# Heads' sums turned by VectorE's 32x32 blocks instead of TensorE's transposes, with a new order of steps

**Profile.** One profiled execution on the slowest core, in us unless ns is written; L12 is line 12 of the kernel. 1 busy time (PEld: TensorE's weight loads), 2 busy tenths in 40 slices (PEclk: granted clock), 3 DMA queues, 4 the chain that ended last, 5 costly groups with the idle time before them and its releaser, 6 DMA issues.

```text
span 651.9 us, 14038 instructions
## 1 busy us (share of the span) xinstructions
PE 611.8 (94%) x5568; PEld 527.4 (81%) x5568; DVE 481.1 (74%) x935; ACT 267.9 (41%) x432; POOL 200.5 (31%) x244
## 2 busy tenths in 40 slices
PE   1878989999999999999999999999999999998977
PEld 0455547989889888989888988889898989887977
DVE  6776647876877888787879797878878796863442
ACT  2230345452444445354444345444534444444412
POOL 1540232332233232323332333323232332333313
PEclk9986779999999999999999999999999999998989
DMA  8133030302122322213040312222221303010000
GB/s 229 44 130 113 10 123 6 113 18 98 37 69 62 98 66 69 81 46 102 9 127 14 107 42 82 66 82 67 71 79 33 115 2 116 17 35 1 18 18 17
DMA packets 44113, 42.86 MB, mean 66 GB/s; under 512 B 4528, under 2 KB 42512, under 8 KB 44048
## 3 DMA queue, kind: packets, MB, share of 16 engines
q1 hardware_dynamic: 44048, 41.96, 20.7%
HBM read 12.32 MB, written 4.19 MB: 25 GB/s over the span
## 4 chain that ended last, share of the span: by engine, by line
PE 77%; DVE 19%; issue 2%; POOL 1%; ACT 0%; DVEq 0%; ACTq 0%; POOLq 0%
PE ring L605 13%; PE ring L606 11%; PE ring L607 11%; PE ring L689 6%; PE pair L657 6%; PE ring L612 5%; DVE M L547 5%; PE ring L614 5%; PE ring L613 5%; PE ring L596 4%; PE pair L681 3%; DVE Z L526 3%; PE pair L633 3%; DVE pair L541 2%; PE ring L696 2%
## 5 line engine op out<-in xcount | busy, mean ns | idle before, releaser
L605 PE MATMUL ring<-YT,WGUh 128*128 128x256 f32 x512 | 153.4, 300 | 0.1
L547 DVE TENSOR_REDUCE M<-pair 128x2 f32<-128x288 f32 (+1 forms) x256 | 134.7, 570 | 15.4 <-PE pair L666 11.7
L606 PE MATMUL ring<-YT,WGUh 128*128 128x256 f32 x512 | 144.9, 283 | 0.0
L607 PE MATMUL ring<-YT,WGUl 128*128 128x256 f32 x512 | 144.5, 282 | 0.0
L452 ACT ACTIVATE P<-pair 128x800 f32<-128x800 f32 x128 | 107.1, 838 | 87.5 <-PE pair L681 87.4
L410 POOL TENSOR_TENSOR IN<-GU,IN 128x512 fp32r<-128x512 f32 x64 | 82.2, 1284 | 161.0 <-ACT IN L415 161.0
L605 PEld LDWEIGHTS ring<-YT,WGUh 128*128 128x128 f32 x512 | 97.1, 190 | 6.8 <-issue 3.6
L606 PEld LDWEIGHTS ring<-YT,WGUh 128*128 128x128 f32 x512 | 97.3, 190 | 0.0
L607 PEld LDWEIGHTS ring<-YT,WGUl 128*128 128x128 f32 x512 | 96.9, 189 | 0.0
L402 POOL TENSOR_SCALAR_AFFINE_SELECT P<-P 128x448 f32<-128x448 f32 x64 | 37.6, 588 | 172.7 <-ACT P L452 172.7
L577 DVE SCALAR_TENSOR_TENSOR GU<-GU,ring 128x512 f32<-128x512 f32 x64 | 44.0, 688 | 61.1 <-ACT GU L473 61.0
(11 more groups left out here) (79 smaller groups left out, 1115.1 us busy)
## 6 DMA issues: line engine op xcount, KB each, us to landing
QM<-QK SPq DMA_DIRECT2D x96, 128.0 KB, 2.1
KS<-QK SPq DMA_DIRECT2D x96, 128.0 KB, 2.1
X<-x SPq DMA_DIRECT2D x32, 256.0 KB, 2.9
out<-X SPq DMA_DIRECT2D x16, 256.0 KB, 2.2
OVER<-over SPq DMA_DIRECT2D x4, 256.0 KB, 9.1
TAP<-points SPq DMA_DIRECT2D x4, 192.0 KB, 7.3
POWER<-powers SPq DMA_DIRECT2D x4, 192.0 KB, 7.6
P<-wqk SPq DMA_DIRECT2D x1, 512.0 KB, 5.5
```

The lines of the kernel that those rows point to most:

```text
L547: i = nc.vector.tensor_reduce(out=M[:, t % 2, it, :].rearrange("p (a k) -> p a k", a=2)[:, :, n], in_=pr[:, :, cols], axis=AX.X, op=ALU.ma ...
L605: mm(o, wh[:, kb, c], act[:, 0, kb, :], start=j == 0 and kb == 0, stop=False, skip_group_check=True)
L606: mm(o, wh[:, kb, c], act[:, 1, kb, :], start=False, stop=False, skip_group_check=True)
L607: i = mm(o, wl[:, kb, c], act[:, 0, kb, :], start=False, stop=False, skip_group_check=True)
```

**Timings so far.**

| | us |
|---|---|
| median of 3 runs | 655.34 (653.92 to 655.53) |
| the profiled execution | 653.66 |
| its span | 651.9 |
| TensorE busy (PE) | 611.8 (94%) |
| VectorE busy (DVE) | 481.1 (74%) |
| ScalarE busy (ACT) | 267.9 (41%) |
| GpSimd busy (POOL) | 200.5 (31%) |
| chain that ended last: PE / DVE / issue / POOL | 77% / 19% / 2% / 1% |

**Reference program.**

```python
def _L0_attn_ref(x, wq, wk, wv, wo):            # x is (16, 256, 256), 16 heads of 16
    q = (x @ wq.T).reshape(b, s, N_HEADS, HEAD_DIM)      # k and v likewise
    scores = jnp.einsum('bihd,bjhd->bhij', q, k) * scale
    mask = idx[None, :] - idx[:, None] > WINDOW // 2     # j - i > 16 is left out
    scores = jnp.where(mask[None, None, :, :], -jnp.inf, scores)
    attn = jax.nn.softmax(scores, axis=-1)
    out = jnp.einsum('bhij,bjhd->bihd', attn, v).reshape(b, s, d)
    return out @ wo.T

def _L0_ffn_ref(hidden_states, gate_cp, up_cp, down_cp):
    gate_w = spline_reconstruct(gate_cp, INTER, HIDDEN)  # Catmull-Rom, 1024 x 256 weights
    up_w = spline_reconstruct(up_cp, INTER, HIDDEN)      # from 2033 control points each
    down_w = spline_reconstruct(down_cp, HIDDEN, INTER)
    inter = jax.nn.silu(gate) * up                       # gate, up: hidden @ weights
    return jnp.einsum('bsi,hi->bsh', inter, down_w)

x = x + _L0_attn_ref(_layernorm(x), wq, wk, wv, wo)
x = x + _L0_ffn_ref(_layernorm(x), gate_cp, up_cp, down_cp)
```

**Patch.** The heads' sums (av) were copied by ScalarE to SBUF, turned by TensorE (ot: eight transposes a turn), divided by VectorE out of PSUM, turned back by TensorE (on: four transposes), and split into high and low out of PSUM. Now VectorE turns each group in blocks of 32x32 on its way out of PSUM (av, 128x256, four a turn), divides in SBUF (ot), and turns the result back, again in blocks of 32x32 (128x256, two a turn); ScalarE and VectorE take high and low from SBUF (on). The rows of `wo` are permuted on the host to fit. TensorE and the ring have no steps ot and on any more. mb does not wait for TensorE's on any more. The two matmuls of a spline chunk have banks of their own in the ring (wj, ws), in place of a pair of banks shared with s1 and sc; several waits on the weights' parts are finer, some waits are new; and `PERIOD` and all offsets are others.

```diff
-PERIOD = 33.072
+PERIOD = 39.245
...
-TURN = [("x", 0, 1, 1, -105.34, 0), ("la", 0, 1, 1, -95.48, 0), ("lb", 0, 1, 1, -79.59, 0),
-             ("zt", 0, 1, 1, -76.63, 0), ("qk", 0, 2, 1, -73.4, 5.337),
-             ("ld", 0, 2, 1, -67.98, 5.504), ("s1", 0, 8, 1, -56.63, 2.968),
...
-             ("sc", 0, 8, 1, -23.54, 2.968), ("av", 0, 4, 1, -16.84, 7.028),
-             ("ot", 0, 2, 1, 7.19, 1.368), ("on", 0, 1, 1, 10.91, 0), ("wo", 0, 1, 1, 13.21, 0),
...
+TURN = [("x", 0, 1, 1, -53.66, 0), ("la", 0, 1, 1, -34.06, 0), ("lb", 0, 1, 1, -29.23, 0),
+             ("zt", 0, 1, 1, -13.23, 0), ("qk", 0, 2, 1, -8.02, 24.811),
+             ("ld", 0, 2, 1, -7.56, 17.71), ("s1", 0, 8, 1, 16.39, 3.098), ("mt", 0, 1, 1, 41.57, 0),
+             ("v", 0, 1, 1, 50.31, 0), ("sc", 0, 8, 1, 55.65, 3.098), ("av", 0, 4, 1, 64.77, 5.875),
+             ("xr", 0, 1, 1, 70.45, 0), ("ot", 0, 2, 1, 79.75, 2.705), ("on", 0, 1, 1, 84.46, 0),
...
-RING = ("zt", "qk", "v", "mt", "av", "ot", "on", "wo", "z2", "ga", "up", "dn")
-PAIRS = ("s1", "sc", "ws")
+RING = ("wj", "ws", "zt", "qk", "v", "mt", "av", "wo", "z2", "ga", "up", "dn")
+PAIRS = ("s1", "sc")
...
# ScalarE
-                elif what == "av":
-                    act.wait_ge(av_made, nth("av", t, n))
-                    if n == 0 and t:
-                        act.wait_ge(ot_made, nth("ot", t - 1, 1))
-                    copy(OT[:, n, :], bank(what, t, n)[:, 0:S]).then_inc(av_done, 1)
                 elif what == "on":
-                    act.wait_ge(on_made, nth("on", t, 0))
+                    act.wait_ge(ot_turned, nth("ot", t, 1))
...
-                    copy(OTT[:, 0, :, :], halves(bank(what, t, n)[:])).then_inc(on_high, 1)
+                    copy(OTT[:, 0, :, :], OT[t % 2][:, 0:KB, :]).then_inc(on_high, 1)
# VectorE
                 elif what == "ws":
-                    dve.wait_ge(ws_made, n + 1)
+                    dve.wait_ge(wj_made, n + 1)
...
-                    if what == "mb":
-                        dve.wait_ge(on_made, nth("on", t, 0))
...
+                elif what == "av":
+                    dve.wait_ge(av_made, nth("av", t, n))
+                    if n < KB and t >= 2:
+                        dve.wait_ge(on_high, nth("on", t - 2, 0))
+                    nc.vector.transpose(OT[t % 2][:, n, :], bank(what, t, n)[:, 0:S]).then_inc(av_done, 1)
                 elif what == "ot":
-                    dve.wait_ge(ot_made, nth("ot", t, n))
+                    dve.wait_ge(av_done, nth("av", t, 2 * n + 1))
...
-                    heads = bank(what, t, n)[:].rearrange("p (h c) -> p h c", c=2 * DH)
-                    nc.vector.reciprocal(R[:, n, :], heads[:, :, DH]).then_inc(recip_done, 1)
+                    heads = OT[t % 2][:, 2 * n:2 * n + 2, :].rearrange("p g (b c) -> p g b c", c=2 * DH)
+                    nc.vector.reciprocal(R[:, n, :, :], heads[:, :, :, DH]).then_inc(recip_done, 1)
                     dve.wait_ge(recip_done, nth("ot", t, n))
-                    tt(Z[t % 2][:, n, :].rearrange("p (h c) -> p h c", c=DH), heads[:, :, 0:DH],
-                       R[:, n, :].unsqueeze(2).broadcast_to([128, H, DH]), ALU.mult).then_inc(ot_done, 1)
+                    tt(Z[t % 2][:, n, :].rearrange("p (b g c) -> p g b c", g=2, c=DH), heads[:, :, :, 0:DH],
+                       R[:, n, :, :].unsqueeze(3).broadcast_to([128, 2, S // 32, DH]), ALU.mult).then_inc(ot_done, 1)
+                    dve.wait_ge(ot_done, nth("ot", t, n))
+                    nc.vector.transpose(OT[t % 2][:, n, :], Z[t % 2][:, n, :]).then_inc(ot_turned, 1)
                 elif what == "on":
                     dve.wait_ge(on_high, nth("on", t, 0))
-                    low(OTT[:, 1, :, :], halves(bank(what, t, n)[:]), OTT[:, 0, :, :]).then_inc(on_low, 1)
+                    low(OTT[:, 1, :, :], OT[t % 2][:, 0:KB, :], OTT[:, 0, :, :]).then_inc(on_low, 1)
# TensorE
-                elif what == "ws" and (n % 2 or n >= 8):
...
+                elif what in ("wj", "ws"):
+                    m, j = chunk(n)
+                    part = ("wj", "ws").index(what)
                     pe.wait_ge(rows_loaded, DMA)
...
                 elif what == "qk":
-                    pe.wait_ge(raw_low, 3)
+                    pe.wait_ge(raw_low, 1)
...
-                elif what == "ot":
-                    pe.wait_ge(av_done, nth("av", t, NG - 1))
-                    for g in range(NG):
-                        i = turn_to(bk[:, g * 128:(g + 1) * 128], OT[:, g, n * 128:(n + 1) * 128], ID[:])
-                    i.then_inc(ot_made, 1)
-                elif what == "on":
-                    pe.wait_ge(ot_done, nth("ot", t, 1))
-                    turn_rows(bk, Z[t % 2], on_made)
...
                 elif what in ("ga", "up"):
-                    pe.wait_ge(ws_low, 8)
+                    pe.wait_ge(ws_low, 4 if n < 2 else 8)
```

More of the change, by code:

```diff
@@ L45 @@
 CHUNKS = 3 * NQ // 512
+PIECES = (0, 2, 1, 3)
 def spline_grid():
@@ L87, in spline_tables @@
             over[:, COLUMNS[0]].astype(np.float32))
-PERIOD = 33.072
+PERIOD = 39.245
 def steps(table):
     return [(what, n + by * i, at + gap * i) for what, n, count, by, at, gap in table for i in range(count)]
[L100 to L104, removed]
[26 rows of a table removed]
-TURN = [("x", 0, 1, 1, -105.34, 0), ("la", 0, 1, 1, -95.48, 0), ("lb", 0, 1, 1, -79.59, 0),
[8 rows of a table removed]
+START = [("raw", 0, 1, 1, -593.01, 0), ("tap", 0, 4, 1, -526.75, 66.401), ("split", 0, 1, 1, -500.12, 0),
[3 rows of a table added]
+OWN = {0: [("la", 0, 1, 1, -1778.17, 0), ("lb", 0, 1, 1, -1210.53, 0), ("zt", 0, 1, 1, -559.6, 0),
[38 rows of a table added]
+TURN = [("x", 0, 1, 1, -53.66, 0), ("la", 0, 1, 1, -34.06, 0), ("lb", 0, 1, 1, -29.23, 0),
[8 rows of a table added]
 def steps_of_start():
@@ L146, in steps_of_turn @@
 def steps_of_turn(t):
-    return steps(FIRST_TURNS[t] if t < len(FIRST_TURNS) else TURN)
+    return steps(OWN.get(t, TURN))
 def all_steps():
@@ L193, in places @@
             had[b] = what, t, n
-            free[b] = at["y", t, 0] if what == "dn" else k
+            free[b] = at["y", t, 0] if what == "dn" else at["ws", t, n] if what == "wj" else k
     return bank, before
@@ L235, in build @@
         P = sb("P", [128, 2, 4, SW])
-        OT = sb("OT", [128, NG, S])
-        R = sb("R", [128, TT, H])
+        OT = [sb(f"OT{i}", [128, NG, S]) for i in range(2)]
+        R = sb("R", [128, 2, 2, S // 32])
         MT = sb("MT", [H, S], F32R)
@@ L243, in build @@
             TAP = early.enter_context(nc.sbuf_tensor("TAP", [96, NQ], F32))
+            OVER = early.enter_context(nc.sbuf_tensor("OVER", [128, NQ], F32))
             POWER = early.enter_context(nc.sbuf_tensor("POWER", [96, NQ], F32))
-            OVER = early.enter_context(nc.sbuf_tensor("OVER", [128, NQ], F32))
             W = early.enter_context(nc.sbuf_tensor("W", [128, 4, 512], F32))
@@ L262, in build @@
             "half_filled", "filled", "raw_high", "raw_low", "tapped", "ws_over", "ws_sum", "ws_high", "ws_low"))
[L263 to L266, removed]
+        zt_made, qk_made, v_made, s1_made, mt_made, sc_made, av_made, wo_made, z2_made = map(sem, (
+            "zt_made", "qk_made", "v_made", "s1_made", "mt_made", "sc_made", "av_made", "wo_made", "z2_made"))
+        ga_made, up_made, dn_made, wj_made, ws_made = map(sem, ("ga_made", "up_made", "dn_made", "wj_made", "ws_made"))
         zt_high, qk_high, v_done, exp_done, av_done, on_high, z2_high, tanh_done, in_high = map(sem, (
             "zt_high", "qk_high", "v_done", "exp_done", "av_done", "on_high", "z2_high", "tanh_done", "in_high"))
-        zt_low, qk_low, max_done, mt_done, recip_done, ot_done, on_low, wo_done, z2_low, ga_done, up_done, y_done = map(
-            sem, ("zt_low", "qk_low", "max_done", "mt_done", "recip_done", "ot_done", "on_low", "wo_done", "z2_low",
+        zt_low, qk_low, max_done, mt_done, recip_done, ot_done, ot_turned, on_low, wo_done, z2_low, ga_done, up_done, y_done = map(
+            sem, ("zt_low", "qk_low", "max_done", "mt_done", "recip_done", "ot_done", "ot_turned", "on_low", "wo_done", "z2_low",
                   "ga_done", "up_done", "y_done"))
@@ L285, in emptied @@
                 return max_done, nth("max", t, n)
-            done = {"zt": zt_low, "qk": qk_low, "v": v_done, "mt": mt_done, "av": av_done, "ot": ot_done, "on": on_low,
+            done = {"zt": zt_low, "qk": qk_low, "v": v_done, "mt": mt_done, "av": av_done,
                     "wo": wo_done, "z2": z2_low, "ga": ga_done, "up": up_done, "sc": exp_done,
-                    "ws": ws_sum}[what]
+                    "wj": ws_over, "ws": ws_sum}[what]
             return done, nth(*step)
@@ L303, in chunk @@
         def chunk(u):
-            return (u % 2, u // 2) if u < 8 else (2, u - 8)
+            return (u % 2, PIECES[u // 2]) if u < 8 else (2, u - 8)
         def spline_part(u, part):
@@ L333, in _ @@
```

(54 more changed lines are left out.)

**Outcome.** The edit saved 4.9% of the run time.

| | before | after |
|---|---|---|
| median, us | 655.0 (653.92 to 655.53, 4 runs) | 622.52 (621.75 to 623.74, 4 runs) |
| ratio | 1 | 0.9508 (95% interval 0.9488 to 0.9528) |
| the profiled execution / its span, us | 653.66 / 651.9 | 623.74 / 622.0 |
| TensorE / VectorE / ScalarE busy, us | 611.8 / 481.1 / 267.9 | 597.9 / 511.4 / 244.2 |
| mean granted clock | 0.973 | 0.964 |

A forecast was written before the change was run, and what follows sets the result against it. The prediction took TensorE to set the pace in the steady stretch, busy 35.68 of 36 us. Its terms gave 655.3 - 20.9 - 3 + 3 - 3 = 631.4 us; it predicted 631 us, between 616 and 650.

The forecast's parts named there:

- TensorE sets the pace, and twelve transposes are 20.9 us: Steady turns: twelve transposes leaving TensorE, 0.109 us each, save 1.31 us a turn, 20.9 us in 16 turns.
- TensorE's wait ahead of the turning of the second layernorm's result, counted at 3 us: Ahead of z2: TensorE waited 8.7 us in all; mb loses its wait for TensorE, so 3 us were counted as gained.
- VectorE gets 2.55 us a turn and still fits, at 93% of 34.1 us: Steady turns: six block turns at 0.425 us raise VectorE from 29.1 to 31.7 us, within TensorE's turn of 34.1 us.
- 3 us given back for small waits of TensorE: Where scores and maxima are dense, small waits of TensorE appear because VectorE is 93% busy; 3 us added back.
- 3 us in the start: At the start, separate banks for spline products, finer waits and the new order fill some TensorE gaps, saving 3 us.
- The strongest way to the other side: VectorE as new limit: block turns at 0.750 us, turns of 36 us with gaps, about 664 us; slower given 0.10.

**Why the prediction was right on the time, and where its steps missed.**

The kernel became 32.5 us faster, and the main cause is twofold. The block turns take twelve transposes a turn off TensorE, and the new order of the list makes room for VectorE's 2.66 us in their place. Each half by itself gives next to nothing: the block turns in the old order 653.47 us against 655.13 (ratio 0.9971), the new order with the old turning 654.06 against 655.01 (ratio 0.9986), both together 622.52 (ratio 0.9508). The new order here includes the splines' separate banks and the finer waits, which were not tried apart from it. The length of a steady turn says why. It is TensorE's own work plus its waits, in us:

| kernel | turn | of it waits | TensorE's work |
|---|---|---|---|
| before | 35.47 | 0.32 | 35.15 |
| block turns, old order | 35.03 | 1.05 | 33.98 |
| the same, turning 32 of 256 columns | 34.29 | 0.41 | 33.88 |
| new order, transposes on TensorE | 35.57 | 0.41 | 35.16 |
| both, the change | 33.77 | 0.00 | 33.77 |
| the change and twelve transposes more | 35.05 | 0.00 | 35.05 |
| the change and six block turns more | 34.85 | 0.97 | 33.88 |

The work column has two values only, near 35.1 with the transposes and near 33.9 without. The waits depend on how VectorE's work fits the order. With the block turns in the old order 7.0 us of the steady turns' gain were left, and 5.3 us of them were lost outside the steady turns, at a granted clock of 0.76 from 60 to 116 us where the kernel before had 0.87.

**TensorE sets the pace, and twelve transposes are 20.9 us.** Right. The prediction took 0.109 us for one. With twelve put back into the changed kernel the time rose by 21.6 us, 1.27 us a turn.

**TensorE's wait ahead of the turning of the second layernorm's result, counted at 3 us.** The size was too small and its reason wrong. The prediction held that VectorE's normalization (mb) gains by losing its wait for TensorE's transposes of the step on. In the chain of the kernel before, on was long done:

```profile
305.01 0.59 PE ring L596 x4
...
310.79 0.70 DVE X L570
311.51 0.77 DVE ST L512 x2
...
313.76 0.68 DVE M L547
314.44 1.51 DVE Z L526 x2
...
316.09 0.63 PE ring L596 x4
```

The transposes of on begin at 305.01 us and the normalization at 314.44; between them stand VectorE's addition, statistics and the maxima of other scores, in the list's order. So VectorE came late in its own queue, and it was slow there: a subtraction ran on GpSimd beside the pair of normalizations (both are shown further below), and the pair took 1.59 us. Between 150 and 560 us TensorE waited nine times, about 0.32 us each:

```profile
PE ring L596 <- DVE Z L526: 2.9, 9, 0.3
```

Those are the nine turns in which the subtraction ran beside the pair, which took 1.58 or 1.59 us. In the two other turns of that time, at 174 and 209 us, the pair stood alone, took 0.73 us, and TensorE did not wait. The difference of 0.86 us is more than the wait. In the steady turns of the kernel after, the pair stands alone:

```profile
340.69 0.73 DVE L539 TENSOR_SCALAR Z<-X,MV,RSTD 128x256 f32<-128x256 f32 x2
```

The new order also leaves more time from the addition to the turning, 8.6 us instead of 5.3. No run changed only one of the two, but the two turns without the overlap show that the old order had no such wait where the subtraction stayed clear of the pair. The wait's end is worth 0.32 us a turn, 5.1 us if taken for all 16 turns.

**VectorE gets 2.55 us a turn and still fits, at 93% of 34.1 us.** It fits, as forecast: the six take 2.66 us by their durations, and VectorE was busy for 33.2 of 36 us, 92%. But this step spoke of shares only. The same work in the old order made TensorE wait 1.05 us a turn, and a turn became 0.44 us shorter instead of 1.70; shrinking the block turns to an eighth there brought 640.56 us. So the share did not decide: TensorE waited with VectorE at 86% in the old order, and did not at 92% in the new one. The prediction treated the new order as a matter of the start, and so could not have told the change from the block turns alone.

**3 us given back for small waits of TensorE.** This is the term that failed most plainly: the waits in the steady turns went to zero instead of growing. The warning behind it was sound for the block turns in the old order, where the waits cost 0.73 us a turn more, 12 us in all.

**3 us in the start.** Start and end together gave 5.3 us: 32.5 us less 16 turns of 1.70 us. In the first 116 us TensorE was busy for 96.7 us instead of 88.9, but its granted clock from 60 to 116 us was 0.70 instead of 0.87, which took part of it back. From 548 us to the end TensorE had 4.5 us of gaps where the kernel before had 9.1. How much of this comes from the single spline matmuls, the finer waits or the order was not separated.

The sum: forecast 20.9 + 3 - 3 + 3 = 23.9 us, measured 32.5. Of the 8.6 us missing, 5.1 us are the steady turns' waits: the forecast's two terms for them, 3 us gained and 3 us given back, cancelled, and the measured waits vanished. Start and end are 2.3 us more than forecast, and 1.2 us come from TensorE's work, which fell by 1.38 us a turn and not by 1.31. The time lay in the range of 616 to 650 us. Part of that is luck: the reason that the prediction gave for VectorE's work fitting in, its share of the turn, holds as well for the block turns in the old order, which took 653.47 us.

**The strongest way to the other side**, VectorE as the new limit at 0.750 us for a block turn, did not happen: it takes 0.445 us. The 0.750 us was a mean of two kinds. The normalization into Z had a median of 0.409 us and a longest of 1.345 us in the kernel before, and the longest of the steady turns fall together with a subtraction on GpSimd. From the timelines of GpSimd and VectorE, kernel before:

```profile
314.20 1.28 POOL L410 TENSOR_TENSOR IN<-GU,IN 128x512 fp32r<-128x512 f32 x1 [0.67 <-ACT IN L415]
...
314.36 1.59 DVE L526 TENSOR_SCALAR Z<-X,MV,RSTD 128x256 f32<-128x256 f32 x2
```

The Trainium skill, page "SBUF — State Buffer", section "SBUF: two separate sides", says that VectorE and GpSimd share one pair of ports to SBUF: where VectorE's instruction is in a two-port mode, or has two inputs in SBUF, whichever of the two engines starts first holds the pair for its whole instruction, and the other stands still. By that rule, the trace agrees: this pair of normalizations began 0.16 us after the subtraction and took 1.59 us, where a pair of the same size elsewhere in the turn took 0.73 us, and its first instruction ended 0.14 us after the subtraction did. In which mode the normalization runs, the trace does not show. The block turn out of SBUF is not slowed beside such a subtraction. With the block turns in the old order, one of the two in a steady turn ran beside it, and all 32 took 445 to 447 ns. GpSimd and VectorE there:

```profile
310.61 1.30 POOL L410 TENSOR_TENSOR IN<-GU,IN 128x512 fp32r<-128x512 f32 x1 [1.83 <-ACT IN L415]
...
310.66 0.45 DVE L563 STREAM_TRANSPOSE OT<-Z 128x256 f32<-128x256 f32 x1
```

What stays open is which single move in the new order makes the room: the divisions now stand one by one between parts of gate and up, and there is more between the output projection and z2. Both were only moved together.

**What to carry to other kernels.**

When work moves from the engine that sets the pace to one that is 80 to 90% busy, its place in that engine's queue decides whether anything is gained: here the same move was worth 0.3% in the old order and 5% in an order laid out for it. Write the length of a repeated turn as work plus waits of the pacing engine, for each half of the change by itself; two halves that each measure as nothing can be worth 30 us together. Before blaming a semaphore for a wait, look in the chain at when the thing waited for was done, at what its producer had ahead in its own queue, and at whether the producer itself took longer than the same instruction elsewhere.

**What was not expected of the hardware.**

- TensorE's clock was lower in the start of the changed kernel although TensorE was busier: granted 0.70 with 54.5 of 56 us busy (60 to 116 us), against 0.87 with 50.9 us busy before, that is more time at 1.2 instead of 2.4 GHz. In the same stretch the new order with the old transposes had 0.70 too, and the block turns in the old order had 0.76, so each half lowered it; why stays open. The Trainium skill, page "TensorE: Matmul & The Clock Gate", section "What's actually happening", ties the clock to how busy the engine has been; in this stretch the measured rows do not follow from busy time alone. It cost an estimated 5 us over the whole kernel: a mean granted clock of 0.964 of 622.0 us leaves out 22.4 us, 0.973 of 651.9 us leaves out 17.6 us.
- VectorE began to delay TensorE well before it was full: with six block turns more in the changed kernel it was busy for 33.97 of 36 us (94%) and TensorE waited 1.0 us of 36; with the block turns in the old order, which was not made for them, VectorE was busy for 31.1 of 36 us (86%) and TensorE waited 1.08 us.
